# An attention stage on one Trainium2 core: casts, normalising, residual halves, the score maximum and the value quantisation placed elsewhere in the head

## The chip, the core and the metric

The kernel runs on one core of one Trainium2 chip. The metric is device time in microseconds (us) of one launch. A core has five engines with queues of their own: TensorE (PE in the profile; PEld are its weight loads), VectorE (DVE), ScalarE (ACT), GpSimd (POOL) and SyncE (SP), which here issues most DMAs.

## The reference

Two layers on x of 8 samples x 512 channels x 32x32 pixels, float32. The change touches layer 0 alone:

```python
h = group_norm(xf, gn_w, gn_b)                       # T = 1024 pixels
qkv = jnp.einsum('oc,bct->bot', qkv_w, h) + qkv_b[None, :, None]
q, k, v = jnp.split(qkv.reshape(b * 8, -1, T), 3, axis=1)     # 8 heads of 64 channels
q, k, v = fake_quant(q), fake_quant(k), fake_quant(v)  # 8 bits, one scale for a whole tensor:
#   clip(round(x / scale) + zp, 0, 255), then (xq - zp) * scale
w = jax.nn.softmax(jnp.einsum('bct,bcs->bts', q * s, k * s), axis=-1)
a = jnp.einsum('bts,bcs->bct', w, v).reshape(b, c, T)
a = jnp.einsum('oc,bct->bot', proj_w, a) + proj_b[None, :, None]
return (xf + a).reshape(b, c, *spatial)
```

Layer 1 (a 1x1 convolution to 1536 channels, a 5x5 depthwise one with 8x8 mixing, linear attention with 64 heads, a projection and batch norm with residual) follows and is the same before and after.

## The kernel before, in words

The stages run one after the other: `norm_and_qkv`, `quant_params`, `attention0`, `linear_attention`, `project_and_normalise`. Only `attention0` is touched. Its unit is a **sample** (8 of them: the first and the last unrolled, the six between in a loop of two), a sample is 8 **heads** `h`, a head 8 **steps** `j` of 128 key positions. Each engine runs a program of its own over the same (sample, head, step), and semaphores alone tie them together. In step j of head h:

- PE makes the transposed scores of tile j (`shifted`, L680, two matmuls 128x512 into one of two PSUM slots `ps_x`; three extra rows of an operand carry minus the row maximum), then weighs the values with the exponentials of the tile four steps back (`weigh`, L696, LAG = 4: 16 matmuls, high and low bf16 parts, into `ps_o`), then makes two half tiles of untransposed scores for a later head (`scores`, L658, into two PSUM halves `ps_s`), of which only the row maximum is wanted.
- ACT takes the exponential of the slot (`exp`, L828), POOL the bf16 remainder of it (`exp_lo`, L580, `remainder`), DVE two row maxima (`maxima`, L877). A slot of `ps_x` is written again when ACT has read it two tiles later; a half of `ps_s` when DVE has.
- The halves run ahead: in step j PE makes half tiles 2j + AHEAD and the next (of 16 in a head). When the 16 maxima of the next head are there, DVE reduces them and splits the result into three bf16 pieces (`max_pieces`, L884, L886, L888, before the maxima of step 5). PE turns the pieces into rows (`rows`, L671, behind step 6) and ACT copies them to the operand (`evac_rows`, L788).

Beside this, at fixed steps: `normalise` (DVE, L897 and L903, ahead of step 4: the finished head is divided by its sum; PE's `weigh` of the next head waits for it), `turn` (PE L706, ACT L794, step 1 of odd heads: two heads are transposed), `project` (PE L719 and L721, eight float32 matmuls of the previous sample's projection and two that add the residual x; behind step 3 of heads 1 to 7, and behind step 5 of head 7; none in the first sample, and the last sample's follow at the end), `evac_proj` (ACT, L802, twice), `residual_low` (DVE, L893, step 5: the low half of the result for layer 1), after which SP stores three tensors. Quantisation of the queries and keys of two heads (a pair): SP loads the pair once the integers of the pair before are made (`load_pair`, it waits for `q_int`), ACT scales both (`scale_pair`, L771, step 1 of odd heads), DVE clips both (`quantise`, L855, step 3 of odd heads), ACT makes bf16 integers (`integers`, L783, steps 5 and 7 of odd heads, 1 and 3 of even ones). The values of the next sample are quantised by DVE in three instructions (`quantise_v`, L863, L866, L872, step 1 of heads 2, 4 and 6). SP's queue in a sample is: values of the next sample, pair 2, store 0, pair 3, stores 1 and 2, pair 0 of the next sample, stores 3 and 4, pair 1, stores 5 to 7, residual x.

## Time and profile before

| | us |
|---|---|
| median of 3 runs (4060.53 to 4073.27) | 4072.51 |
| the profiled execution | 4073.54 |
| its span, first to last instruction | 4071.8 |
| granted clock of TensorE over the span, share of full | 0.948 |

How to read it: a row of a group names line, engine and operation, what it writes and reads, the number of instructions, busy us and the mean ns of one, then the engine's idle time before them and who ended it. PEclk is the share of TensorE's full clock that was granted; 1.0 is 2.4 GHz and 0.5 is 1.2 GHz. `attention0` lies between 588 and some 2,000 us. Line numbers in the rows are those of the kernel before.

### The profile page before, as it was taken

How to read it: one execution, taken by the hardware profiler on the slowest of the kernel's cores; microseconds unless marked ns; L12 is line 12 of the kernel's file. 1: busy time of each engine (PE TensorE's matmuls, PEld its weight loads, DVE VectorE, ACT ScalarE, POOL GpSimd, SP SyncE). 2: the span in 40 equal slices, each digit the busy share in tenths (PEclk: the TensorE clock that was granted, in tenths of full speed). 3: DMA queues.
4: the chain of work that ended last, by engine and by line, in shares of the span. 5: the costliest groups of instructions: out<-in, count | busy, mean ns of one | idle time of the engine just before them, and what ended most of it. 6: DMA issues, size and time to landing. Idle time of an engine off the chain costs nothing. (4 is left out here: it accounts for less than half of the span.)

```text
span 4071.8 us, 73190 instructions
## 1 busy us (share of the span) xinstructions
PE 3516.7 (86%) x29712; PEld 2095.8 (51%) x29712; DVE 2133.9 (52%) x2890; ACT 1639.5 (40%) x1646; POOL 1272.7 (31%) x910
## 2 busy tenths in 40 slices
PE   6999957887788788888869999999999999849991
PEld 3444424444444444444437776776677677624440
DVE  5666567777777777777213344254324633331114
ACT  4223236666666666666323223233323332211113
POOL 3011028777677767677400001001101100000001
PEclk9999978999999999999889999999999999979996
DMA  5333231112212121211288667767776786223337
GB/s 201 124 140 124 102 131 43 43 48 84 100 43 89 43 85 58 84 55 62 76 292 295 217 228 248 270 254 241 262 246 228 271 293 220 83 98 104 99 119 299
DMA packets 200286, 621.11 MB, mean 153 GB/s; under 512 B 22500, under 2 KB 78436, under 8 KB 172312
## 3 DMA queue, kind: packets, MB, share of 16 engines
q1 hardware_dynamic: 172016, 517.51, 36.5%
q0 software_dynamic: 27584, 98.57, 6.3%
q8 instruction: 242, 3.96, 0.4%
q14 instruction: 84, 0.69, 0.1%
q10 hardware_dynamic: 360, 0.37, 0.0%
HBM read 446.14 MB, written 169.86 MB: 151 GB/s over the span
## 5 line engine op out<-in xcount | busy, mean ns | idle before, releaser
L580 POOL TENSOR_TENSOR exp_lo<-exp 128x1024 bf16<-128x1024 f32 x512 | 1022.1, 2021 | 416.0 <-ACT exp L828 412.2
L877 DVE TENSOR_REDUCE max_parts<-ps_s 128x1 f32<-128x512 f32 x1024 | 653.5, 683 | 325.2 <-PE ps_s L658 316.7
L828 ACT ACTIVATE exp<-ps_x,score_scale 128x1024 f32<-128x1024 f32 x512 | 552.3, 1111 | 85.6 <-PE ps_x L680 80.9
L658 PE MATMUL ps_s<-k_int,q_int 128*128 128x512 bf16 x1024 | 365.0, 405 | 182.7 <-DVE max_parts L877 152.6
L1236 PE MATMUL ps_x<-rows_of_x,tap_band 64*64 64x256 f32 x7680 | 425.3, 379 | 0.9 <-issue 0.9
L1417 DVE STREAM_TRANSPOSE conv<-conv_of_x 128x1024 f32<-128x1024 f32 x96 | 184.7, 1925 | 420.3 <-ACT conv_of_x L1363 420.3
L1405 DVE STREAM_TRANSPOSE rows_of_x<-qkv 128x1024 f32<-128x1024 f32 x96 | 190.2, 1981 | 362.0 <-ACT qkv L1321 248.2
L1236 PEld LDWEIGHTS ps_x<-rows_of_x,tap_band 64*64 64x64 f32 x7680 | 315.7, 132 | 107.3 <-issue 3.1
L680 PE MATMUL ps_x<-q_int,k_int 128*128 128x512 bf16 x1024 | 327.8, 404 | 43.1 <-ACT exp L828 33.5
L696 PE MATMUL ps_o<-v_int,exp 128*128 128x65 bf16 x4096 | 332.0, 197 | 31.7 <-DVE o_t L903 29.5
L696 PEld LDWEIGHTS ps_o<-v_int,exp 128*128 128x128 bf16 x4096 | 301.5, 101 | 104.4 <-issue 46.3
L696 PE MATMUL ps_o<-v_int,exp_lo 128*128 128x65 bf16 x4096 | 331.5, 197 | 0.0
L1209 PE MATMUL ps_x<-x_high_in,w_qkv_high 128*128 128x512 f16 x768 | 293.6, 382 | 37.6 <-DVE w_qkv_low L1398 26.7
L696 PEld LDWEIGHTS ps_o<-v_int,exp_lo 128*128 128x128 bf16 x4096 | 282.8, 100 | 65.2 <-issue 12.1
L1209 PE MATMUL ps_x<-x_high_in,w_qkv_low 128*128 128x512 f16 x768 | 292.8, 381 | 0.0
L1209 PE MATMUL ps_x<-x_low_in,w_qkv_high 128*128 128x512 f16 x768 | 292.8, 381 | 0.0
L719 PE MATMUL ps_x<-o_c,w_proj 128*128 128x512 f32 x512 | 250.3, 635 | 46.1 <-ACT exp L828 42.2
L1321 ACT ACTIVATE qkv<-ps_x 128x1024 f32<-128x1024 f32 x96 | 98.3, 1024 | 449.3 <-PE ps_x L1209 449.3
L1363 ACT ACTIVATE conv_of_x<-ps_x 128x1024 f32<-128x1024 f32 x96 | 98.3, 1024 | 350.4 <-PE ps_x L1236 350.4
L658 PEld LDWEIGHTS ps_s<-k_int,q_int 128*128 128x128 bf16 x1024 | 88.6, 99 | 278.6 <-DVE max_parts L877 241.4
L1558 PE MATMUL ps_y<-att_high_in,w_proj_high 128*128 128x512 f16 x512 | 195.0, 381 | 34.9 <-DVE w_proj_low L1590 34.9
L1104 POOL DMA_DIRECT2D att_high_scr<-att_high_stage x64 | 34.8, 544 | 554.4 <-DVE att_low_stage L1449 553.9
(159 smaller groups left out, 5780.4 us busy)
## 6 DMA issues: line engine op xcount, KB each, us to landing
x_high_in<-x_high SPq DMA_DIRECT2D x96, 1024.0 KB, 5.1
x_low_in<-x_low SPq DMA_DIRECT2D x96, 1024.0 KB, 8.1
tap_band<-tap_table_scr SPq DMA_DIRECT2D x384, 170.0 KB, 3.5
qk_scr<-qkv_stage SPq DMA_DIRECT2D x64, 512.0 KB, 2.6
k_relu_t_scr<-k_relu_t POOLq DMA_DIRECT2D x64, 512.0 KB, 7.1
k_relu_t_back<-k_relu_t_scr SPq DMA_DIRECT2D x64, 512.0 KB, 7.6
v_scr<-qkv_stage SPq DMA_DIRECT2D x32, 512.0 KB, 2.6
q_pair<-qk_scr SPq DMA_DIRECT2D x32, 512.0 KB, 3.7
```

Of the source, the lines that this page charges most:

```text
L580: nc.gpsimd.tensor_tensor(ex_lo[j][:], ex[j][:], ex[j][:].bitcast(BF16)[:, 1::2], ALU.subtract).then_inc(lo_made, 1)
L658: nc.tensor.matmul(ps_s[half][:], qa[h % 4][:, i * P:(i + 1) * P], ka[h % 4][:, half * HALF:(half + 1) * HALF], start=True, stop=True).the ...
L680: last = nc.tensor.matmul(slot[:, half, :], ka[h % 4][:, j * P:(j + 1) * P], qa[h % 4][:, half * HALF:(half + 1) * HALF], start=True, stop ...
L696: last = nc.tensor.matmul(sums[:, i // 4, i % 4, :], lhsT, va[par][:, j, h, :], start=(j == 0 and i % 4 == 0 and not lo), stop=(j == NB - ...
L719: nc.tensor.matmul(slot[:, 0, :], w[:, t, ct * P:(ct + 1) * P], oc[par][:, t, cols], start=(t == 0), stop=False)
L828: nc.scalar.activation(ex[j][:], flat(xslot(b, key, first)[:]), ACT.Exp, scale=keep["score_scale"][:]).then_inc(x_evac, 1)
L877: nc.vector.tensor_reduce(part[h % 2][:, u // 2, u % 2:u % 2 + 1], ps_s[u % 2][:], AX.X, ALU.max).then_inc(s_max, 1)
L1209: last = nc.tensor.matmul(slot(key)[:, half, :], wt[u % 2][:, t, :], xt[m % 2][:, t, half * HALF:(half + 1) * HALF], start=(t == 0 and i = ...
L1236: last = nc.tensor.matmul(slot(key)[64 * h:64 * (h + 1), g, il * 256:(il + 1) * 256], lhsT, img[64 * g:64 * (g + 1), 16 * h + 2 * c + il, ...
L1405: nc.vector.transpose(img[:, :, b, 2:2 + SIDE].rearrange("p c y -> p y c"), pixels(raw[b % 2][:])).then_inc(img_made, 1)
L1417: nc.vector.transpose(pixels(cv[b % 2][:])[:, :, ::-1], rows.rearrange("p c y -> p y c")).then_inc(cv_made, 1)
L1558: last = nc.tensor.matmul(ps[n % BANKS][:], wt[:, t, ct * P:(ct + 1) * P], at[i % 2][:, t, :], start=(t == 0 and k == 0), stop=(t == KT - ...
```

## The change

- AHEAD is 8 instead of 6, so the last maxima of the next head fall into step 3.
- `max_pieces` is divided: DVE reduces (`max_of_parts`, step 3), POOL makes the two subtractions behind its remainder of step 3; PE's `rows`, still behind step 6, wait for POOL.
- `normalise` and `residual_low` move into step 3 behind the maxima; the residual half is that of the head before (that of head 5 is made in head 7, step 0; 6 and 7 in steps 5 and 7 of head 7).
- `scale_pair` is parted: q in step 7 of even heads, k in step 0 of odd ones. `quantise` is parted: q and k in steps 1 and 2 of odd heads, over 1,026 columns seen as 27x38 read and 19x54 written. All `integers` are made in step 3, ahead of `evac_proj`.
- `quantise_v` works in 4 parts of 1,024 columns, in steps 0, 1, 2 and 6 of heads 2, 4 and 6.

Its diff, cut to the changed lines (semaphore declarations left out):

```diff
@@ -440,7 +440,9 @@
     LAG = 4
-    AHEAD = 6
+    AHEAD = 8
+    WIDE = N + 2
+    VPARTS = 4
@@ -450,8 +452,8 @@
         identb = sb("identb", [P, P], BF16)
-        qf = sb("q_pair", [P, N])
-        kf = sb("k_pair", [P, N])
+        qf = sb("q_pair", [P, WIDE])
+        kf = sb("k_pair", [P, WIDE])
@@ -565,6 +569,8 @@
         nc.gpsimd.memset(zero_rows[:], 0.0)
+        for buf in (qf, kf):
+            nc.gpsimd.memset(buf[:, N:WIDE], 0.0)
@@ -579,10 +585,23 @@
+        def max_pieces(b, h):
...
+            pc, up = rests[h % 2], pieces[h % 2]
+            pool.wait_ge(max_ready, 8 * b + h + 1)
+            nc.gpsimd.tensor_tensor(pc[:, :, 1], pc[:, :, 0], up[:, :, 0], ALU.subtract).then_inc(rest_made, 1)
+            pool.wait_ge(rest_made, 8 * b + h + 1)
+            nc.gpsimd.tensor_tensor(pc[:, :, 2], pc[:, :, 1], up[:, :, 1], ALU.subtract).then_inc(split_max, 1)
...
+        max_pieces(0, 0)
...
             for h in range(HEADS0):
+                nb_, nh = (b, h + 1) if h < 7 else (b + 1, 0)
...
                     remainder(b, h, j, xnum(b, ("st", h, j), first) + 1)
+                    if j == 3 and not (last and h == 7):
+                        max_pieces(nb_, nh)
@@ -595,12 +614,12 @@
                 sp.wait_ge(q_int, 4 * g)
-            sp.dma_start(qf[:], io["qk_scr"][bass.ds(b, 1), hp].rearrange("a p n -> p (a n)")).then_inc(q_in, 16)
-            sp.dma_start(kf[:], io["qk_scr"][bass.ds(b, 1), 4 + hp].rearrange("a p n -> p (a n)")).then_inc(q_in, 16)
+            sp.dma_start(qf[:, 0:N], io["qk_scr"][bass.ds(b, 1), hp].rearrange("a p n -> p (a n)")).then_inc(q_in, 16)
+            sp.dma_start(kf[:, 0:N], io["qk_scr"][bass.ds(b, 1), 4 + hp].rearrange("a p n -> p (a n)")).then_inc(q_in, 16)
...
             if not (isinstance(b, int) and b == 0):
-                sp.wait_ge(v_round, b)
+                sp.wait_ge(v_round, VPARTS * b)
@@ -666,7 +685,7 @@
             free_x(n)
-            pe.wait_ge(max_ready, 8 * b + h + 1)
+            pe.wait_ge(split_max, 8 * b + h + 1)
@@ -689,7 +708,7 @@
                 if h == 0:
-                    pe.wait_ge(v_round, b + 1)
+                    pe.wait_ge(v_round, VPARTS * (b + 1))
@@ -765,11 +784,11 @@
     def _(act):
-        def scale_pair(g):
+        def scale_pair(g, m):
+            buf = (qf, kf)[m]
             act.wait_ge(q_in, 32 * (g + 1))
-            for m, buf in enumerate((qf, kf)):
-                nc.scalar.activation(buf[:], buf[:], ACT.Identity, bias=magic[:, 0:1],
-                                     scale=keep["qinv"][:, m:m + 1]).then_inc(q_scaled, 1)
+            nc.scalar.activation(buf[:, 0:N], buf[:, 0:N], ACT.Identity, bias=magic[:, 0:1],
+                                 scale=keep["qinv"][:, m:m + 1]).then_inc(q_scaled, 1)
@@ -780,7 +799,7 @@
             act.wait_ge(q_round, 2 * g + m + 1)
-            nc.scalar.activation(dst[h % 4][0:D0, :], src[e * D0:(e + 1) * D0, :],
+            nc.scalar.activation(dst[h % 4][0:D0, :], src[e * D0:(e + 1) * D0, 0:N],
@@ -805,11 +824,13 @@
         act.wait_ge(prep, 2)
-        scale_pair(0)
+        for m in range(2):
+            scale_pair(0, m)
...
                 integers(h, m, 0)
-        scale_pair(1)
+        for m in range(2):
+            scale_pair(1, m)
@@ -827,6 +848,12 @@
                                          scale=keep["score_scale"][:]).then_inc(x_evac, 1)
+                    if j == 3 and h % 2 == 1 and not (last and h >= 5):
+                        for m in range(2):
+                            integers(h + 3, m, 4 * b + (h + 3) // 2)
+                    if j == 3 and h % 2 == 0 and not (first and h == 0) and not (last and h == 6):
+                        for m in range(2):
+                            integers(h + 3, m, 4 * b + (h + 2) // 2)
@@ -835,12 +862,10 @@
                             evac_rows((h + 1) % 8, n, slot)
-                    if h % 2 == 1 and j == 1 and not (last and h >= 5):
-                        scale_pair(4 * b + (h + 3) // 2)
-                    if h % 2 == 1 and j in (5, 7) and not (last and h >= 5):
-                        integers(h + 3, j // 7, 4 * b + (h + 3) // 2)
-                    if h % 2 == 0 and j in (1, 3) and not (first and h == 0) and not (last and h == 6):
-                        integers(h + 3, j // 3, 4 * b + (h + 2) // 2)
+                    if h % 2 == 0 and j == 7 and not (last and h >= 4):
+                        scale_pair(4 * b + (h + 4) // 2, 0)
+                    if h % 2 == 1 and j == 0 and not (last and h >= 5):
+                        scale_pair(4 * b + (h + 3) // 2, 1)
@@ -848,16 +873,18 @@
     def _(dve):
-        def quantise(g):
...
-            for m, buf in enumerate((qf, kf)):
-                dve.wait_ge(q_scaled, 2 * g + m + 1)
-                nc.vector.tensor_scalar(buf[:], buf[:], keep["qlow"][:, m:m + 1], keep["qhigh"][:, m:m + 1],
-                                        ALU.max, ALU.min).then_inc(q_round, 1)
...
-        def quantise_v(b, par, stage, used):
...
-            flat_v = vf[:].rearrange("p j n -> p (j n)")
+        def quantise(g, m):
...
+            buf = (qf, kf)[m]
+            dve.wait_ge(q_scaled, 2 * g + m + 1)
+            nc.vector.tensor_scalar(buf[:].rearrange("p (a n) -> p a n", a=19), buf[:].rearrange("p (a n) -> p a n", a=27),
+                                    keep["qlow"][:, m:m + 1], keep["qhigh"][:, m:m + 1],
+                                    ALU.max, ALU.min).then_inc(q_round, 1)
...
+        def quantise_v(b, par, stage, i, used):
...
+            rows = slice(2 * i, 2 * i + 2)
+            flat_v = vf[:, rows, :].rearrange("p j n -> p (j n)")
@@ -869,7 +896,7 @@
                     dve.wait_ge(av_done, used)
-                nc.vector.tensor_scalar(va[par][:, :, :, 0:D0], vf[:].rearrange("p j (h c) -> p j h c", c=D0),
+                nc.vector.tensor_scalar(va[par][:, rows, :, 0:D0], vf[:, rows, :].rearrange("p j (h c) -> p j h c", c=D0),
@@ -877,15 +904,10 @@
-        def max_pieces(b, h):
+        def max_of_parts(b, h):
...
             dve.wait_ge(s_max, 128 * b + 16 * h + 16)
-            pc, up = rests[h % 2], pieces[h % 2]
-            ch.done(nc.vector.tensor_reduce(pc[:, :, 0], part[h % 2][:], AX.X, ALU.max, negate=True))
-            ch.wait()
-            ch.done(nc.vector.tensor_tensor(pc[:, :, 1], pc[:, :, 0], up[:, :, 0], ALU.subtract))
-            ch.wait()
-            nc.vector.tensor_tensor(pc[:, :, 2], pc[:, :, 1], up[:, :, 1], ALU.subtract).then_inc(max_ready, 1)
+            nc.vector.tensor_reduce(rests[h % 2][:, :, 0], part[h % 2][:], AX.X, ALU.max, negate=True).then_inc(max_ready, 1)
@@ -904,21 +926,25 @@
-        PRO = 2 + 2
+        PRO = 2 * VPARTS
         ch = Chain(dve, chain, 0, PRO)
-        quantise(0)
+        for m in range(2):
+            quantise(0, m)
...
             maxima(0, 0, u)
-        max_pieces(0, 0)
+        max_of_parts(0, 0)
...
         for stage in range(3):
-            quantise_v(0, 0, stage, None)
+            for i in range(VPARTS):
+                quantise_v(0, 0, stage, i, None)
...
             maxima(0, 1, u)
-        quantise(1)
+        for m in range(2):
+            quantise(1, m)
...
-        PER = 2 + 8 * 2 + 8
+        VSTEPS = (0, 1, 2, 6)
+        PER = 2 * VPARTS + 8
@@ -931,23 +957,26 @@
                 for j in range(NB):
-                    if j == LAG and not (first and h == 0):
-                        n_turn = None
-                        if ph % 2 == 0 and not (first and ph == 0):
-                            n_turn = xnum(b, ("turn", (h - 3) // 2 % 4), first) + 1
-                        normalise(8 * b + h - 1, ph, n_turn)
-                    if j == 5 and not (last and h == 7):
-                        max_pieces(nb_, nh)
...
                         maxima(*half)
-                    if j == 5 and h > 0 and not first:
-                        residual_low(h - 1, xnum(b, ("proj", h - 1)) + 1)
-                    if j == 7 and h == 7 and not first:
-                        residual_low(7, xnum(b, ("proj", 7)) + 1)
-                    if j == 3 and h % 2 == 1 and not (last and h >= 5):
-                        quantise(4 * b + (h + 3) // 2)
-                    if j == 1 and h in (2, 4, 6) and not last:
-                        quantise_v(b + 1, 1 - par, h // 2 - 1, None if first else 64 * b)
+                    if j == 3:
+                        if not (last and h == 7):
+                            max_of_parts(nb_, nh)
+                        if not (first and h == 0):
+                            n_turn = None
+                            if ph % 2 == 0 and not (first and ph == 0):
+                                n_turn = xnum(b, ("turn", (h - 3) // 2 % 4), first) + 1
+                            normalise(8 * b + h - 1, ph, n_turn)
+                    if not first:
+                        if j == (0 if h == 7 else 3) and h > 1:
+                            residual_low(h - 2, xnum(b, ("proj", h - 2)) + 1)
+                        if j in (5, 7) and h == 7:
+                            m = 6 + (j == 7)
+                            residual_low(m, xnum(b, ("proj", m)) + 1)
+                    if j in (1, 2) and h % 2 == 1 and not (last and h >= 5):
+                        quantise(4 * b + (h + 3) // 2, j - 1)
+                    if j in VSTEPS and h in (2, 4, 6) and not last:
+                        quantise_v(b + 1, 1 - par, h // 2 - 1, VSTEPS.index(j), None if first else 64 * b)
```

ACT at the end of an even head and in the odd head behind it (first sample; L783/L802 are the integers, L771/L790 the scaling, L788/L807 the rows). Before:

```order
L828 ACTIVATE exp<-ps_x,score_scale 128x1024 x3
L788 ACTIVATE q_int<-ps_x 3x1024
L828 ACTIVATE exp<-ps_x,score_scale 128x1024
L776 DMA q_int<-zero_rows 3x1024
L828 ACTIVATE exp<-ps_x,score_scale 128x1024 x2
L794 ACTIVATE o_c<-ps_x,q_scale 128x1024
L771 ACTIVATE q_pair<-q_pair,magic,q_inv 128x1024
L771 ACTIVATE k_pair<-k_pair,magic,q_inv 128x1024
L828 ACTIVATE exp<-ps_x,score_scale 128x1024 x4
```

Now:

```order
L849 ACTIVATE exp<-ps_x,score_scale 128x1024 x3
L807 ACTIVATE q_int<-ps_x 3x1024
L849 ACTIVATE exp<-ps_x,score_scale 128x1024
L790 ACTIVATE q_pair<-q_pair,magic,q_inv 128x1024
L795 DMA q_int<-zero_rows 3x1024
L849 ACTIVATE exp<-ps_x,score_scale 128x1024
L790 ACTIVATE k_pair<-k_pair,magic,q_inv 128x1024
L849 ACTIVATE exp<-ps_x,score_scale 128x1024
L813 ACTIVATE o_c<-ps_x,q_scale 128x1024
L849 ACTIVATE exp<-ps_x,score_scale 128x1024 x2
```

The scaling of q now stands at the end of the even head, ahead of the odd head's first exponential, and that of k behind this exponential; before, both stood together behind the transposed heads' copy (L794).

DVE in a head that quantises a part of the values (first sample; L877/L904 are the maxima, two in each step). Before:

```order
L877 TENSOR_REDUCE max_parts<-ps_s 128x1 x10
L863 TENSOR_SCALAR v_in<-v_in,q_inv 128x4096
L877 TENSOR_REDUCE max_parts<-ps_s 128x1 x4
L897 RECIPROCAL rden<-ps_o 128x8
L903 TENSOR_TENSOR o_t<-ps_o,rden 128x4x64 x2
L877 TENSOR_REDUCE max_parts<-ps_s 128x1 x2
L884 TENSOR_REDUCE max_rests<-max_parts 128x8
L886 TENSOR_TENSOR max_rests<-max_rests 128x8
L888 TENSOR_TENSOR max_rests<-max_rests 128x8
```

Now:

```order
L904 TENSOR_REDUCE max_parts<-ps_s 128x1 x10
L890 TENSOR_SCALAR v_in<-v_in,q_inv 128x1024
L904 TENSOR_REDUCE max_parts<-ps_s 128x1 x2
L890 TENSOR_SCALAR v_in<-v_in,q_inv 128x1024
L904 TENSOR_REDUCE max_parts<-ps_s 128x1 x2
L890 TENSOR_SCALAR v_in<-v_in,q_inv 128x1024
L904 TENSOR_REDUCE max_parts<-ps_s 128x1 x2
L910 TENSOR_REDUCE max_rests<-max_parts 128x8
L919 RECIPROCAL rden<-ps_o 128x8
L925 TENSOR_TENSOR o_t<-ps_o,rden 128x4x64 x2
L904 TENSOR_REDUCE max_parts<-ps_s 128x1 x6
L890 TENSOR_SCALAR v_in<-v_in,q_inv 128x1024
```

One instruction of 4,096 columns has become four of 1,024, three of them with only two maxima between; the two subtractions (L886, L888) are gone from this engine, and the division has moved next to the reduction.

POOL, which before had nothing but the remainders here (L580), now:

```order
L586 TENSOR_TENSOR exp_lo<-exp 128x1024 x4
L592 TENSOR_TENSOR max_rests<-max_rests 128x8
L594 TENSOR_TENSOR max_rests<-max_rests 128x8
L586 TENSOR_TENSOR exp_lo<-exp 128x1024 x8
L592 TENSOR_TENSOR max_rests<-max_rests 128x8
L594 TENSOR_TENSOR max_rests<-max_rests 128x8
```

The two subtractions stand behind the fourth remainder of each head.

## Rows read from the trace of the kernel before

**Rows 1.** page of the profile: the span

```profile
span 4071.8 us, 73190 instructions
```

**Rows 2.** samples 1 and (sum) 1 to 6: us, busy of PE PEld DVE ACT POOL, PEclk

```profile
736.90:915.30 178.40, 145.98 (x1457) 81.48 (x1456) 137.74 (x195) 116.38 (x118) 128.70 (x65) 0.95 0.13 46
...
sum 1089.90, PE 884.77 PEld 492.63 DVE 827.28 ACT 700.00 POOL 772.11; mean PE 147.46 PEld 82.11 DVE 137.88 ACT 116.67 POOL 128.68
```

**Rows 3.** same view: sample 0

```profile
587.70:736.90 149.20, 113.52 (x1318) 66.37 (x1319) 116.66 (x181) 103.64 (x98) 127.00 (x64) 0.87 0.12 43
```

**Rows 4.** waits of PE, samples 1 to 6: us in total, times, longest

```profile
PE ps_s L658 <- DVE max_parts L877: 122.1, 96, 3.3
PE ps_x L719 <- ACT exp L828: 39.1, 24, 2.3
PE ps_x L680 <- ACT exp L828: 22.1, 25, 1.3
```

**Rows 5.** timeline of PE, sample 2, head 2: start us, us, ...

```profile
1010.66 0.39 PE L658 MATMUL ps_s<-k_int,q_int 128*128 128x512 bf16 x1 [3.32 <-DVE max_parts L877]
1011.48 5.29 PE L719 MATMUL ps_x<-o_c,w_proj 128*128 128x512 f32 x8
...
1017.47 0.59 PE L680 MATMUL ps_x<-q_int,k_int 128*128 128x512 bf16 x2
...
1022.75 0.61 PE L671 MATMUL ps_x<-identb,max_rests 128*3 128x128 bf16 x8
```

**Rows 6.** timeline of DVE, same head

```profile
1005.89 4.11 DVE L866 TENSOR_SCALAR v_in<-v_in,q_low,q_high 128x4096 f32<-128x4096 f32 x1
```

**Rows 7.** stretch behind that wait, columns as in Rows 2

```profile
1011.48:1014.90 3.42, 3.42 (x6) 1.34 (x6) 1.81 (x5) 0.00 (x0) 2.12 (x2) 0.50 0.00 0
```

**Rows 8.** timeline of DVE, head 3 of sample 2, then head 0 of sample 4

```profile
1040.91 1.69 DVE L886 TENSOR_TENSOR max_rests<-max_rests 128x8 f32<-128x8 f32 x1
1042.63 1.82 DVE L888 TENSOR_TENSOR max_rests<-max_rests 128x8 f32<-128x8 f32 x1
...
1291.35 0.17 DVE L886 TENSOR_TENSOR max_rests<-max_rests 128x8 f32<-128x8 f32 x1
```

**Rows 9.** line 855: ns min/median/max of its two groups

```profile
L855 DVE TENSOR_SCALAR q_pair<-q_pair,q_low,q_high x32: 802/805/2077, 554.6 to 1890.9; 128x1024 f32<-128x1024 f32 x32
L855 DVE TENSOR_SCALAR k_pair<-k_pair,q_low,q_high x32: 805/2455/2458, 555.7 to 1891.6; 128x1024 f32<-128x1024 f32 x32
```

**Rows 10.** groups by form: xcount | busy us, mean ns | idle before us

```profile
L893 DVE TENSOR_TENSOR x_low_stage<-y_stage,x_high_stage 128x512 f16<-128x512 f32 x56 | 83.4, 1489 | 11.0 <-ACT x_high_stage L802 11.0
L328 DVE TENSOR_REDUCE high<-qkv_stage 128x1 f32<-128x1024 f32 x7 | 8.5, 1220 | 8.6 <-ACT qkv_stage L237 8.5
L580 POOL TENSOR_TENSOR exp_lo<-exp 128x1024 bf16<-128x1024 f32 x512 | 1022.1, 2021 | 416.0 <-ACT exp L828 412.2
L1092 POOL TENSOR_TENSOR tap_band<-tap_band,band_inside 128x80 f32<-128x80 f32 x96 | 31.1, 324 | 465.4 <-DMA tap_band<-tap_table_scr 448.6 <-DVE w_pointwise_blocks L1456 16.8
```

**Rows 11.** timeline of PE, head 3 of sample 2, full clock

```profile
1028.15 1.04 PE L706 MATMUL ps_x<-ident,o_t 128*128 128x128 f32 x8
1029.03 0.59 PE L680 MATMUL ps_x<-q_int,k_int 128*128 128x512 bf16 x2
...
1030.40 0.61 PE L680 MATMUL ps_x<-q_int,k_int 128*128 128x512 bf16 x2
...
1033.65 3.70 PE L719 MATMUL ps_x<-o_c,w_proj 128*128 128x512 f32 x8 [1.56 <-ACT exp L828]
...
1038.05 0.59 PE L680 MATMUL ps_x<-q_int,k_int 128*128 128x512 bf16 x2
```

**Rows 12.** timeline of ACT, end of head 0 and head 1 of sample 4

```profile
1295.00 2.12 ACT L828 ACTIVATE exp<-ps_x,score_scale 128x1024 f32<-128x1024 f32 x2
...
1300.68 1.24 ACT L771 ACTIVATE q_pair<-q_pair,magic,q_inv 128x1024 f32<-128x1024 f32 x1 [0.37 <-DMA k_pair<-qk_scr]
```

**Rows 13.** DMA issues from 1280 to 1300 us: KB each, median us to landing

```profile
k_pair<-qk_scr SPq DMA_DIRECT2D x1, 512.0 KB, 11.9
```

More of the change, by code:

```diff
@@ L489, in attention0 @@
         max_ready = sem("c_max_ready")
+        rest_made = sem("c_rest_made")
+        split_max = sem("c_split_max")
         x_ready = sem("c_x_ready")
```

## The prediction

> **What bounds the kernel now.** I began with the span [rows 1]: 4,071.8 us, of which the attention stage is the 1,400 us from 588 to some 1,988. Then busy time by stretch, one for each sample: the six samples of the loop take 1,089.9 us, 181.7 each, and PE is busy for 147.5 of them, POOL for 128.7, DVE for 137.9, ACT for 116.7 [rows 2]. No engine is full. PE is the nearest to it, and the next view, who PE waited for, says what keeps it from there: in the six samples 122.1 us for DVE's maxima, 39.1 and 22.1 for ACT's exponentials [rows 4]; that is 183.3 / 6 = 30.6 us in a sample.
>
> What PE must do in a sample at full clock comes from the timeline of an undisturbed stretch [rows 11]. One step (shifted scores, weighing, half tiles) lasts from 1029.03 to 1030.40, 1.37 us; a turn from 1028.15 to 1029.03, 0.88; a projection from 1033.65 to 1038.05, 4.40. The rows of the maximum take about 0.6 [rows 5]. So 64 x 1.37 + 8 x 0.6 + 4 x 0.88 + 8 x 4.4 = 87.7 + 4.8 + 3.5 + 35.2 = **131.2 us**. The other 50.5 of 181.7 are the 30.6 of waits above, about 9 of low clock (a granted 0.95 means 10% of the time at half clock, of which half is lost), and some 11 of waits too small or too scattered for those three rows.
>
> **Where the waits come from.** Three places. (1) The values: one instruction of 4.11 us on DVE [rows 6] keeps the maxima away, PE stands for 3.32 us, and then the projection takes 5.29 us instead of 3.70 [rows 5, 11]: the granted clock fell to 0.50, the 1.2 GHz level, for the 3.4 us behind a wait of 3.3 [rows 7]. (2) The pieces of the maximum: two subtractions of 8 columns that take 0.17 us each where POOL stands idle take 1.69 and 1.82 where it works [rows 8], as long as one of its remainders (2.0 us in the mean [rows 10]). DVE with two inputs in SBUF stands until POOL is through. (3) The scaling of a pair on ACT, two times 1.2 us one behind the other: the project waits 1.56 us for an exponential [rows 11]. The clipping of k behind it takes 2.45 in the median, and 0.80 at the least [rows 9].
>
> **The change, part by part, for one sample of the loop.**
>
> *Pieces to POOL.* Taken from DVE are 16 subtractions, 0.17 to 1.8 us each. On POOL there are 16 more; the nearest row is a subtraction of 80 columns, 0.32 us [rows 10], so about 0.3 each and 5 us in all, between 2 and 12. They stand in POOL's queue behind the remainder of step 3, and in front of that of step 4, for which PE's weighing of four steps later waits. PE has the projection of 4.4 us and three steps until it wants them: nothing for the path. POOL then has 128.7 + 5 = 134 us of work in a sample that I put at 166: that cover is good as long as a sample lasts over some 140.
>
> *Division and residual half into step 3.* DVE does them (0.2 + 2 x 0.42 us, and 1.49 in the mean [rows 10]) while PE projects for 4.4. Between them the maxima stood before. Left: head 0, which has no projection, where the weighing still waits some 1.8 us for the division, and head 7, where two residual halves stand outside a projection, 1.2 each: 1.8 + 2.4 = 4.2. SP's stores follow one half head later; they stand in its queue with the loads of the pairs, which now queue behind a store in heads 2, 4 and 6. A load takes some 5 us beyond its issue and has about 9: at the edge, taken as nothing, at most 1 us for each of three pairs.
>
> *Casts.* Integers in step 3 are 4 x 1.15 us in two heads, beside the projection: nothing. The scaling costs ACT 1.23 on either side of the odd head's first exponential. ACT needs 1.01 us for each exponential in a row (2.12 for two, 1.11 for one [rows 12]) where PE needs 1.37, so it can give back 0.36 in a step. From step 6 of the even head to the turn it has 1.0 of rows, 2.46 of scaling and 4 exponentials, 7.5 us, against PE's 4 x 1.37 + 0.6 = 6.1; one tile of slack takes off part of the 1.4, the copy of the turned heads adds to it. I take 1.5 us for each of 4 pairs: **6**. Behind each of 8 projections ACT's two copies hold the second tile by 0.25: **2**.
>
> *Clipping of q and k in 27x38 and 19x54.* If that makes DVE read through one port, it no longer waits for POOL, and takes what other 1,024-column work of one port takes, 1.22 us [rows 10] (bounds 0.8 and 2.45 [rows 9]). In step 1 the turn hides it; in step 2 what it delays are the maxima of step 3, for which nobody waits until the projection is over. Nothing on the path, at any of these values. The Trainium skill (VectorE: DVE Perf Modes, "What auto-detection actually checks") lets one source use both ports where the outermost dimensions are both even or equal; 27 and 19 are neither, so by it this part does what it says, and no row here has such a shape.
>
> *Values in 4 parts.* A part of 1,024 columns costs what the clipping of q or k cost: 0.80 alone, up to 2.45, 1.5 between the means (q 805 in the median, k 2455 [rows 9]). 12 parts now stand where 3 instructions stood. The part in step 2 is hidden like the clipping of k. Those in steps 0 and 1 are paid by PE, for its half tiles need the maxima 0.1 us before a step is over: 1.3 each. That in step 6 has the 0.6 of the rows beside it: 0.8. Three heads of 3.4: **10.2** (bounds: 3 x 1.5 and 3 x 6.5).
>
> *Half tiles 8 ahead.* It costs nothing and buys the three steps for POOL. That two buffers for maxima are one too few stays: in every second step the second half tile waits 0.2 us. 64 x 0.1, less where another wait covers it: **5**.
>
> *A new wait.* q is now scaled in step 7 of head 0. Its pair is loaded behind the values and the residual x, 4 MB, and landed 11.9 us after its issue [rows 13]: in sample 4 at 1300.68, where even the old place in head 1 waited 0.37 us for it [rows 12]. The new place is the end of the exponential of step 7 of head 0, 1295.00 + 1.1 = 1296.1 [rows 12]. ACT will stand for **4.6 us** there, and behind it the exponentials of head 1; PE stops at the turn. SP's queue is as before, so nothing brings the pair earlier.
>
> *Clock.* Waits of 3 us and more are left at that load alone; I take two stretches of 3.4 us at 0.50 instead of the 5 that 10% of 181.7 makes: 2 x 1.7 = **3.4** lost.
>
> **Sum.** 131.2 + 4.2 + 6 + 2 + 10.2 + 5 + 4.6 + 3.4 = 166.6 us in place of 181.7, 15.1 less, in six samples 91. Sample 0 took 149.2 at a clock of 0.87 [rows 3] and has no projection: the pieces and the scaling save 3.5 in each of 4 odd heads, the values in parts cost 2.5 more in each of three heads: 7 less. The last has no values to quantise and no load that waits; I give it 14 less. 91 + 7 + 14 = 112 us. From the profiled execution's 4,073.5 (1.0 above the median shown) that gives 3,961; I say **3,960**.
>
> **Rivals.**
> - *POOL's hold on DVE takes more than it did.* 12 parts meet POOL where 3 instructions met it. The Trainium skill (SBUF — State Buffer, "shared port pair") calls the pair a lock that whoever is first keeps for its whole instruction; rows 8 agree with 1.69 and 1.82 for 0.17. Worked from rows: if every part takes 2.45, and PE pays 2.3 in steps 0, 1, 2 and 6 alike, a values head costs 9.2 instead of 3.4, 17.4 more in a sample; with three 3.4 us stretches more of low clock (5.1), and 1 us for each load behind a store, 3, a sample is at 192, 10.5 above before: 6 x 10.5 + 15 for sample 0 - 14 = 64 slower, **4,137**. It decides from some 19 us a sample more than my sum. Against it: step 2 is covered, and k's wait came right behind q's. 7%.
> - *The load does not hold ACT*, because values and x land sooner or PE is no faster up to there: 4.6 + 1.7 less in six samples: **3,922**. With values parts near 0.8 (another 2 us a head, 6 a sample) 3,886. 20%.
> - *Half of it comes back*: parts at 2.2 in the three exposed places (5.7 more), pairs late by 1 us (3), one more low stretch (1.7): 10.4 x 6 = 62 back, **4,022**. 18%.
> - *The odd shape still uses both ports*: then q and k wait for POOL as before, 2.45 in steps that are covered: 0.5 a pair, 2 a sample, **3,973**. It lies in the forecast's case.
> - *The waits shift and the sum is nil*: 4,060 to 4,085. 6%.
>
> **How the numbers follow.** The forecast's case has 49%. The range takes in the second and third case with their bounds: 3,885 to 4,045. A measurement of this kernel can tell about 0.3%, 12 us, from no change. Faster by more than that: 49 + 20 + 18 = 87%; within it 6%; slower 7%.
>
> **What would show it.** In the profile after: the waits of PE for maxima fall from 20 us a sample to under 15; a sample of the loop lasts 160 to 172 us; L880 shows 1.1 to 1.3 us for both q and k; the parts of the values lie between 0.8 and 2.5; ACT stands 4 to 6 us before q in the first even head of each loop sample, and the low clock follows there; POOL's small subtractions take 0.1 to 0.6 us and PE's rows never wait for them. Wrong would be: parts of over 2.5 us, a remainder of over 2.5 us in the mean on POOL, or PE's rows waiting for POOL.

## The result, and the profile after

| | us |
|---|---|
| before, median of 4 (4,060.53 to 4,074.06) | 4,072.89 |
| changed, median of 4 (3,935.61 to 3,943.82) | 3,940.51 |
| ratio, 95% interval | 0.9683 (0.9664 to 0.9703) |
| forecast (range) | 3,960 (3,885 to 4,045) |

The change is 132 us faster where 112 were forecast. The page of the profiled execution (3,935.61 us), against [rows 1]:

```profile
span 3933.8 us, 73246 instructions
```

Busy time by stretch, columns as in [rows 2], sample 1 and the sum of samples 1 to 6, then sample 0:

```profile
734.70:893.70 159.00, 141.61 (x1460) 80.57 (x1456) 126.06 (x188) 117.08 (x117) 131.26 (x80) 0.98 0.16 52
...
sum 975.20, PE 854.79 PEld 485.71 DVE 763.68 ACT 703.36 POOL 792.77; mean PE 142.46 PEld 80.95 DVE 127.28 ACT 117.23 POOL 132.13
```

```profile
591.50:734.70 143.20, 111.99 (x1309) 65.51 (x1310) 112.89 (x173) 104.17 (x97) 128.26 (x79) 0.90 0.12 45
```

The six samples fell from 1,089.9 to 975.2 us, 162.5 each in place of 181.7; the granted clock from 0.95 to 0.98 in sample 1 [rows 2]. Sample 0 went from 149.2 to 143.2 [rows 3]. PE's waits in the six samples, against [rows 4]:

```profile
PE ps_s L677 <- DVE max_parts L904: 36.6, 96, 1.3
PE ps_x L725 <- ACT exp L849: 35.9, 23, 5.1
PE ps_x L699 <- ACT exp L849: 23.2, 30, 1.0
PE ps_o L715 <- DVE o_t L925: 9.8, 5, 2.1
```

The half tiles wait 36.6 us for DVE in place of 122.1, and no wait of the projection is left, where it stood 39.1 us for exponentials. In its place the turn now waits 35.9 us. The two sums are alike by chance: what holds ACT ahead of the turn is another thing, and stands in its own waits, same six samples:

```profile
ACT q_pair L790 <- DMA k_pair<-qk_scr: 38.9, 22, 5.0
```

Timeline of ACT and then of PE, heads 0 and 1 of sample 4, where before [rows 12] ACT waited 0.37 us, two exponentials and a turn later:

```profile
1242.93 1.24 ACT L790 ACTIVATE q_pair<-q_pair,magic,q_inv 128x1024 f32<-128x1024 f32 x1 [5.02 <-DMA k_pair<-qk_scr]
1244.08 1.09 ACT L849 ACTIVATE exp<-ps_x,score_scale 128x1024 f32<-128x1024 f32 x1
1245.07 1.23 ACT L790 ACTIVATE k_pair<-k_pair,magic,q_inv 128x1024 f32<-128x1024 f32 x1
```

```profile
1245.22 1.97 PE L725 MATMUL ps_x<-ident,o_t 128*128 128x128 f32 x8 [5.14 <-ACT exp L849]
```

ACT stands 5.02 us before the scaling of q, PE 5.14 before the turn, and the turn itself takes 1.97 us in place of 1.04 [rows 11]: the granted clock in that stretch is 0.50, the 1.2 GHz level.

The small groups: clipping (min/median/max ns), against [rows 9], then the first stage of the values in parts and the first subtraction on POOL:

```profile
L880 DVE TENSOR_SCALAR q_pair<-q_pair,q_low,q_high x32: 806/1204/2519, 555.9 to 1766.2; 128x1026 f32<-128x1026 f32 x32
L880 DVE TENSOR_SCALAR k_pair<-k_pair,q_low,q_high x32: 814/1935/2358, 557.0 to 1769.9; 128x1026 f32<-128x1026 f32 x32
```

```profile
L890 DVE TENSOR_SCALAR v_in<-v_in,q_inv x32: 748/1181/2115, 571.0 to 1603.8; 128x1024 f32<-128x1024 f32 x32
```

```profile
L592 POOL TENSOR_TENSOR max_rests<-max_rests x64: 197/202/655, 571.1 to 1826.3; 128x8 f32<-128x8 f32 x64
```

### The profile page after: what moved, and what is told of

Read it like the earlier page. It is cut to its first block and busy times, and to the rows that moved or that the text cites. A ratio compares the mean times of both kernels' runs of the same rounds, so it can differ in the third digit from the quotient of the medians.

```text
span 3933.8 us, 73246 instructions
## 1 busy us (share of the span) xinstructions
PE 3479.8 (88%) x29712; PEld 2084.4 (53%) x29712; DVE 2055.2 (52%) x2834; ACT 1643.4 (42%) x1646; POOL 1300.8 (33%) x1040
## 3 DMA queue, kind: packets, MB, share of 16 engines
q1 hardware_dynamic: 172016, 517.51, 37.9%
## 5 line engine op out<-in xcount | busy, mean ns | idle before, releaser
L904 DVE TENSOR_REDUCE max_parts<-ps_s 128x1 f32<-128x512 f32 x1024 | 655.9, 683 | 258.4 <-PE ps_s L677 250.7
L849 ACT ACTIVATE exp<-ps_x,score_scale 128x1024 f32<-128x1024 f32 x512 | 560.3, 1113 | 129.4 <-PE ps_x L699 120.5
L1350 ACT ACTIVATE qkv<-ps_x 128x1024 f32<-128x1024 f32 x96 | 98.4, 1025 | 449.5 <-PE ps_x L1238 449.5
L1392 ACT ACTIVATE conv_of_x<-ps_x 128x1024 f32<-128x1024 f32 x96 | 98.4, 1025 | 351.2 <-PE ps_x L1265 351.2
L738 PE MATMUL ps_x<-o_c,w_proj 128*128 128x512 f32 x512 | 232.4, 597 | 3.9 <-DMA x_res<-in_x 3.8
L237 ACT ACTIVATE qkv_stage<-ps_qkv,qk_bias 128x1024 f32<-128x1024 f32 x64 | 71.3, 1114 | 340.1 <-PE ps_qkv L190 340.1
```

Of the source, the lines that this page charges most:

```text
L738: nc.tensor.matmul(slot[:, 0, :], w[:, t, ct * P:(ct + 1) * P], oc[par][:, t, cols], start=(t == 0), stop=False)
L849: nc.scalar.activation(ex[j][:], flat(xslot(b, key, first)[:]), ACT.Exp, scale=keep["score_scale"][:]).then_inc(x_evac, 1)
L904: nc.vector.tensor_reduce(part[h % 2][:, u // 2, u % 2:u % 2 + 1], ps_s[u % 2][:], AX.X, ALU.max).then_inc(s_max, 1)
```

## The experiments

All are edits of the changed kernel unless said otherwise, in three groups of four kernels: e1 to e4, e5 to e8, and e9 to e11 with b1. Each group has its own runs of the kernel before (medians 4,069.5, 4,067.7, 4,070.6), and the ratios are to these; medians are of 4 runs. "The change" below is 3,940.5, 0.9683. A difference of two ratios is turned into us by 4,070. The interval of one ratio is 7 to 10 us to either side, in the second group 14, so a difference carries some 10 us, and 16 where the second group is in it.

| | edit | median | ratio (95%) | against the change |
|---|---|---|---|---|
| e1_v_whole | values in one instruction | 3,951.2 | 0.9712 (0.9695 to 0.9728) | +12 |
| e2_pieces_dve | subtractions on DVE | 3,977.8 | 0.9791 (0.9766 to 0.9815) | +44 |
| e3_casts_back | casts in old steps | 3,934.1 | 0.9674 (0.9658 to 0.9690) | -4 |
| e4_loads_first | SP's order | 3,887.8 | 0.9555 (0.9539 to 0.9571) | -52 |
| e5_plain_shape | 1,024 plain columns | 3,938.6 | 0.9683 (0.9648 to 0.9718) | 0 |
| e6_one_port | one-port clipping | 3,931.4 | 0.9668 (0.9635 to 0.9702) | -6 |
| e7_residual_back | residual in step 5 | 3,916.4 | 0.9631 (0.9597 to 0.9665) | -21 |
| e8_ahead_6 | 6 ahead | 3,942.7 | 0.9695 (0.9660 to 0.9730) | +5 |
| e9_spread_loads | e4, parts elsewhere | 3,853.9 | 0.9475 (0.9459 to 0.9491) | -85 |
| e10_loads_residual_back | e4 and e7 | 3,896.5 | 0.9577 (0.9561 to 0.9593) | -43 |
| e11_loads_casts_back | e4 and e3 | 3,937.6 | 0.9679 (0.9663 to 0.9695) | -2 |
| b1_pieces_alone | before, subtractions on POOL | 4,017.0 | 0.9874 (0.9858 to 0.9890) | before -51 |

### e4: the order of SyncE's queue

```diff
+                    load_pair(b, 2, 4 * b + 2)
                     if not last:
                         load_v(b + 1)
-                    load_pair(b, 2, 4 * b + 2)
...
-                    stores([0])
                     load_pair(b, 3, 4 * b + 3)
-                    stores([1, 2])
+                    stores([0, 1])
                     if not last:
                         load_pair(b + 1, 0, 4 * b + 4)
-                    stores([3, 4])
+                    stores([2, 3])
                     if not last:
                         load_pair(b + 1, 1, 4 * b + 5)
-                    stores([5, 6, 7])
+                    stores([4, 5, 6, 7])
```

> The changed kernel with SyncE's queue in another order alone: pair 2 ahead of the next sample's values, pairs 3, 0 and 1 each ahead of the store that becomes due in the same step. Theory (ACT stands 38.9 us before q in six samples because the pair lands late): most of it goes, part of it had slack, and two or three stretches of low clock go with it: 15 to 45 less, 3,895 to 3,925. Rival (PE has slack there, or x and the pairs fill the DMA engines in any order): 3,935 to 3,945.

52 us less, more than either. ACT's wait and PE's wait at the turn in its six samples, and that stretch (columns as in [rows 2]):

```profile
ACT q_pair L789 <- DMA k_pair<-qk_scr: 0.3, 1, 0.3
PE ps_x L724 <- ACT exp L848: 0.5, 1, 0.5
```

```profile
735.70:1663.90 928.20, 840.77 (x8737) 480.62 (x8734) 769.76 (x1128) 698.69 (x698) 804.94 (x480) 0.99 0.23 81
```

ACT's 38.9 us of waiting became 0.3, and PE's 35.9 at the turn 0.5: that wait of PE came from the late load. The granted clock of the loop went from 0.97 to 0.99, and PE was busy for 840.8 us in place of 854.8 with the same work. The six samples became 47.0 us shorter (975.2 to 928.2), about what these two come to together.

In the change the wait was of two kinds. One was forecast: pair 2 behind values and x, 4.7, 5.0, 1.1 and 3.4 us in head 0 of samples 2, 4, 5 and 6; samples 1 and 3 have none. The other is 0.8 to 2.8 us in heads 2, 4 and 6, in all 18 of them. For this kind: SP's timeline in the changed kernel, head 2 of sample 4, then the integers on ACT that make the pair due, and the residual half on DVE that the first store waits for:

```profile
1274.94 0.35 SPq L634 DMA_DIRECT2D x_scr<-y_stage  x1
1275.47 0.36 SPq L634 DMA_DIRECT2D x_high<-x_high_stage  x1
1275.93 0.40 SPq L634 DMA_DIRECT2D x_low<-x_low_stage  x1
1276.62 0.35 SPq L617 DMA_DIRECT2D q_pair<-qk_scr  x1
1277.16 0.35 SPq L618 DMA_DIRECT2D k_pair<-qk_scr  x1
```

```profile
1270.54 1.13 ACT L802 ACTIVATE k_int<-k_pair,magic 64x1024 bf16<-64x1024 f32 x1
```

```profile
1273.04 1.87 DVE L915 TENSOR_TENSOR x_low_stage<-y_stage,x_high_stage 128x512 f16<-128x512 f32 x1
```

The integers end at 1271.67, and with them the pair is due. But the store stands ahead of it and waits for the residual half, which ends at 1274.91; the store leaves at 1274.94, its three parts take SP 1.7 us, and the pair leaves at 1276.62, 4.9 us late. ACT starts on it at 1282.37, after a wait of 0.81: the rest of the 4.9 was slack. Before the change the residual half of that store came in the head before, and in the loop SP waited for the integers ahead of all 24 pairs; in the change it does so ahead of 6, those of head 0. SP's waits before, then in the change:

```profile
SPq L598 <- ACT k_int L783: 363.4, 24, 36.0
```

```profile
SPq L617 <- ACT k_int L802: 51.2, 6, 26.6
```

### e7 and e10: the residual halves

```diff
-                                if j == (0 if h == 7 else 3) and h > 1:
-                                    residual_low(h - 2, xnum(b, ("proj", h - 2)) + 1)
...
+                            if j == 5 and h > 0 and not first:
+                                residual_low(h - 1, xnum(b, ("proj", h - 1)) + 1)
...
```

> The changed kernel with the residual halves back in step 5 of the same head (7 in step 7 of head 7), everything else as changed. Theory (1.5 us of DVE beside the projection are free, in step 5 they are paid by the half tiles, 1.2 us in each of 7 heads, against which SyncE's stores no longer stand in front of a load that is due, some 3 us a sample): 3 to 6 us more in a sample, 3,955 to 3,980. Rival (the late stores cost as much as the place wins): 3,930 to 3,948.

> Loads first, as in e4, with the residual halves in step 5 again, as in e7. Theory (e7 was faster than the change only because its stores were out of the way of the loads; the place beside the projection itself is worth 1 us in each of 7 heads): 15 to 45 more than e4, 3,903 to 3,933. Rival (step 3 is no better a place, the gain of e7 was the place): 3,888 or less.

Both expectations missed in size, e7's in sign. Undoing the move is 21 us *faster*. ACT and PE in e7's six samples:

```profile
ACT q_pair L790 <- DMA k_pair<-qk_scr: 17.7, 5, 5.2
```

```profile
PE ps_s L677 <- DVE max_parts L904: 65.4, 137, 1.8
```

The half tiles pay for the residual as supposed (65.4 us in place of 36.6), but ACT's wait for pairs fell from 38.9 to 17.7, in 5 places, all in head 0, in place of 22: those behind stores are gone. With the loads first (e10 against e4) the place beside the projection is worth 9 us, the sign that the theory gives, under its 15, and no more than the uncertainty. So the move of the residual halves, as it was made, cost the change some 20 us, because of the queue that it left alone. The other half of e4's edit is seen between e7 and e10: where no store stands in the way, pair 2 ahead of the values is worth 22 us, uncertain by 16.

### e3 and e11: the casts

The edit puts the scaling of both into step 1 of odd heads, clipping into step 3, integers into 5 and 7 of odd heads and 1 and 3 of even ones.

> The changed kernel with scaling, clipping and integers of q and k back in their old steps. Theory (the casts cost ACT the project's wait and two late exponentials, 2.7 us in an odd head, but q then waits for no load, 6.5 us a sample of ACT's time in the trace of the change): net 0 to 8 us more in a sample, 3,945 to 3,990. Rival (the casts are the main gain): 4,000 or more.

> Loads first, as in e4, with scaling, clipping and integers in their old steps, as in e3. Theory (e3's q waited for no load, so the new order of SyncE gives it nothing, and the casts' new places are worth what e3 and e4 lie apart): 3,925 to 3,937, 40 to 50 more than e4. Rival (the casts' places are worth nothing at all): within 10 of e4.

In the change the new places are worth nothing: 4 us less without them, inside the uncertainty, and below both of e3's theories. PE and ACT in e3's six samples:

```profile
PE ps_x L738 <- ACT exp L849: 35.9, 24, 2.3
```

```profile
ACT q_pair L790 <- DMA k_pair<-qk_scr: 0.6, 1, 0.6
```

The project waits 35.9 us again, but ACT waits 0.6 us for pairs in place of 38.9. With the loads first the new places are worth 50 us (e11 against e4), as e11's first theory has it. Casts and queue are one change: either alone gives nothing, both together 50.

### e2 and b1: the subtractions of the maximum

> The changed kernel with the two subtractions of the maximum back on DVE, directly behind the reduction in step 3. Theory (each waits for a remainder on GpSimd, and they stand before the division): division and residual half end some 3 us later beside a projection of 4.4, so the weighing waits about 2 us in heads 1 to 7 and 3.5 in head 0 and in sample 0: 60 to 110 more, 4,000 to 4,050. Rival (beside the projection they would be hidden on DVE too, and the move to GpSimd was not needed): under 15 more.

> The kernel before with one part of the change alone: the two subtractions on GpSimd behind its remainder of step 4, the reduction on DVE where it was, half tiles 6 ahead. Theory (they kept the half tiles back up to 3.5 us where GpSimd works, in about half of the heads, and let the clock fall behind some): 1.7 us a head in the mean less what the rows wait for GpSimd, 50 to 90 less than before, 3,980 to 4,020. Rival (undoing it cost 36 us, and alone it is worth no more, since other waits take its place): 4,020 to 4,050.

e2's 44 lie between its theories. PE in its six samples (999.2 us in place of 975.2):

```profile
PE ps_s L665 <- DVE max_parts L892: 51.9, 104, 1.3
PE ps_o L703 <- DVE o_t L918: 34.4, 24, 5.1
```

The weighing waits 34.4 us for the division in place of 9.8, the half tiles 51.9 in place of 36.6. That is 40 us, in the place that the theory named; but the turn waits 21.2 in place of 35.9, and the six samples are 24.0 us longer. Of the rest, 11.9 us stand ahead of them, nearly all in sample 0, where no projection covers the division (it waits 32.0 us there in place of 21.0), as the theory had it too. Its sizes were too large: the two subtractions took 0.49 and 0.82 us in the mean in e2's loop; how often POOL was at work beside them was not counted. Alone on the kernel before (b1) the move gives 51 us, at the lower end of its theory. There the rows stand behind POOL:

```profile
PE ps_s L673 <- DVE max_parts L892: 63.8, 57, 3.3
PE ps_x L686 <- POOL max_rests L590: 38.8, 37, 1.3
```

The half tiles' wait fell from 122.1 to 63.8, and 38.8 of it came back as the rows' wait for POOL. Moved without time ahead of it, the split is a new wait.

### e8: half tiles 6 ahead

```diff
-    AHEAD = 8
+    AHEAD = 6
...
-                            if j == 3 and not (last and h == 7):
+                            if j == 4 and not (last and h == 7):
                                 max_pieces(nb_, nh)
```

(and the reduction back to the head of step 5.)

> The changed kernel with half tiles 6 ahead; the reduction of the maxima goes back to the head of step 5 and GpSimd's two subtractions behind its remainder of step 4. Theory (8 ahead buys GpSimd the time): PE's rows behind step 6 wait for GpSimd or GpSimd for DVE, under 1 us a head, 0 to 40 more: 3,940 to 3,980. Rival (6 ahead was enough): within 5 of the changed kernel. Second rival (8 ahead costs something, such as a cover lost): 10 less.

```profile
PE ps_x L690 <- POOL max_rests L594: 12.5, 37, 0.3
```

5 us, not to be told from none: the rows wait 37 times, 0.3 us at most, 12.5 us in all. In b1, with the same 6 ahead, they waited up to 1.3. What differs are the other parts of the change; which of them shortened this wait was not tried.

### e1 and e9: the values

> The changed kernel with the values quantised in one instruction of 4,096 columns in step 1 of heads 2, 4 and 6, as before the change. Theory (parts are cheaper, since one of them is covered and none lets the clock fall): the half tiles wait 3.3 us again and 3.4 us at the lower clock follow, 5 us a head in place of some 2.6, so 7.5 us more in a sample, 40 to 50 more in all: 3,980 to 3,990. Rival (four instructions meet GpSimd four times and lose what they win): 3,920 to 3,945.

12 us, a quarter of the theory and about the uncertainty. PE and ACT in e1's six samples, and that stretch:

```profile
PE ps_s L677 <- DVE max_parts L904: 55.6, 39, 2.7
PE ps_x L725 <- ACT exp L849: 19.2, 7, 5.1
```

```profile
ACT q_pair L790 <- DMA k_pair<-qk_scr: 18.2, 6, 5.0
```

```profile
730.80:1725.50 994.70, 870.41 (x8739) 491.05 (x8734) 725.81 (x1074) 700.17 (x697) 801.10 (x480) 0.95 0.21 73
```

The long instruction does cost the half tiles 19 us more (55.6 against 36.6), and single waits are up to 2.7 us long. Nearly all of it is given back at the turn (19.2 in place of 35.9), since the loads that were late in heads 2, 4 and 6 mostly are not late any more (ACT waits 18.2 us in place of 38.9); why they are in time was not followed. What is left is the clock, the other half of the theory: it is 0.95 in the loop in place of 0.97, PE is busy for 870.4 us in place of 854.8 with the same work, and the loop is 19.5 us longer. (The profiled execution is the slowest of e1's four; its span is 20.8 us longer than that of the change, not 12.) The timeline of DVE in the changed kernel shows the parts themselves:

```profile
1267.28 1.18 DVE L890 TENSOR_SCALAR v_in<-v_in,q_inv 128x1024 f32<-128x1024 f32 x1
1268.38 1.28 DVE L904 TENSOR_REDUCE max_parts<-ps_s 128x1 f32<-128x512 f32 x2
1269.58 1.18 DVE L890 TENSOR_SCALAR v_in<-v_in,q_inv 128x1024 f32<-128x1024 f32 x1
1270.68 1.28 DVE L904 TENSOR_REDUCE max_parts<-ps_s 128x1 f32<-128x512 f32 x2
```

1.18 us each, between two pairs of maxima.

e9 is e4 with the parts placed by what covers them:

```diff
-                VSTEPS = (0, 1, 2, 6)
+                VSTEPS = {0: (2, 6), 1: (3, 6)}
...
-                            if j in VSTEPS and h in (2, 4, 6) and not last:
-                                quantise_v(b + 1, 1 - par, h // 2 - 1, VSTEPS.index(j), None if first else 64 * b)
+                            if j in VSTEPS[h % 2] and h > 1 and not last:
+                                quantise_v(b + 1, 1 - par, h // 2 - 1, 2 * (h % 2) + VSTEPS[h % 2].index(j), None if first else 64 * b)
```

> Loads first, as in e4, and the 12 parts of the values at other places: steps 2 and 6 of heads 2, 4 and 6 and steps 3 (behind the residual half) and 6 of the heads behind them. Theory (parts in steps 0 and 1 are paid by PE, those in 2 and 3 are covered, those in 6 in part): 3 to 5 us less in a sample than e4, 3,855 to 3,875. Rival (beside the projection DVE has no room for one more, and the half tiles pay it in step 4): 3,880 or more.

3,853.9 us, 33 less than e4, 1 us under the theory's range, and below both kernels of the study:

```profile
PE ps_x L698 <- ACT exp L848: 26.4, 30, 1.0
PE ps_s L676 <- DVE max_parts L903: 23.3, 75, 1.5
```

The half tiles wait 23.3 us in place of e4's 37.9. That steps 0 and 1 were the dear ones, as the sum had it, fits this, but e9 also spreads the parts over twice as many heads, and the two were not tried apart. This is the fastest version found, 0.9475 of the kernel before.

### e5 and e6: the clipping of q and k

```diff
# e5
-  nc.vector.tensor_scalar(buf[:].rearrange("p (a n) -> p a n", a=19), buf[:].rearrange("p (a n) -> p a n", a=27),
+  nc.vector.tensor_scalar(buf[:, 0:N], buf[:, 0:N],
...
# e6
+        qr = [sb(f"pair_clipped{i}", [P, 25, 42]) for i in range(2)]
...
+  nc.vector.tensor_scalar(qr[m][:, :, 0:41], buf[:, 0:N + 1],
...
```

> The changed kernel with q and k clipped over 1,024 plain columns in place of 1,026 as 27x38 and 19x54. In the trace of the change the clipping took 0.81 to 2.5 us, as before, and less at its shortest than what 1,026 columns would take at one column a cycle of the fastest one-port row. Theory (both views are contiguous and were joined to one row of 1,026, so the odd shape changed nothing): the durations of the clipping stay as they are, 0.80 at the least and 1.9 in the median for k, and the time is 3,935 to 3,945. Rival (the shape keeps DVE from waiting in part): k's median goes to 2.4 and the time rises by 5 or more.

> The changed kernel with the clipping made so that the two sides cannot be joined or matched: it reads one row of 1,025 columns and writes 25 rows of 41 at a pitch of 42 into a buffer of its own; the integers read that buffer and write 1,025 columns. Theory (now DVE does read through one port): q and k take 1.1 to 1.3 us each, the longest too, whatever GpSimd does; the kernel's time moves by under 6 us, since the place is covered. Rival 1 (this form too waits for GpSimd): durations spread from 0.8 or 1.1 to over 2. Rival 2 (the place is not covered): 10 or more less.

Lines 880 of e5 and 881 of e6:

```profile
L880 DVE TENSOR_SCALAR q_pair<-q_pair,q_low,q_high x32: 804/1008/2473, 556.3 to 1768.8; 128x1024 f32<-128x1024 f32 x32
L880 DVE TENSOR_SCALAR k_pair<-k_pair,q_low,q_high x32: 805/1938/2412, 557.4 to 1772.5; 128x1024 f32<-128x1024 f32 x32
```

```profile
L881 DVE TENSOR_SCALAR pair_clipped<-q_pair,q_low,q_high x32: 1327/1333/1343, 555.1 to 1761.8; 128x1025 f32<-128x1025 f32 x32
L881 DVE TENSOR_SCALAR pair_clipped<-k_pair,q_low,q_high x32: 1332/1333/1335, 556.3 to 1765.5; 128x1025 f32<-128x1025 f32 x32
```

e5's durations spread as those of the change do: the odd shape did nothing. The views 27x38 and 19x54 of one contiguous buffer are the same 1,026 columns in the same order, so the likely reason is that each was joined to one row of 1,026 before the engine saw it. The rows cannot show this, for they give the columns as one product, in e6 too, where the 25 rows of 41 cannot be joined. If they were joined, the rule of the Trainium skill (VectorE: DVE Perf Modes, "What auto-detection actually checks") sees an even, equal dimension and lets the clipping use both ports. In e6 it sees 1,025 against 25, neither even nor equal, and by it the clipping uses one. The trace agrees as far as it goes: all 64 instructions take 1.33 us, whatever POOL does. It costs the kernel nothing and gives it 6 us at most, within the uncertainty: the place is covered.

## Why the prediction was right, and where it was not

- **PE's own work** was put at 131.2 us a sample. The step repeats in 1.35 us at full clock where nothing waits (1225.79 to 1227.14 in the timeline of the change), not 1.37; over 64 steps that is 1.3 us.
- **Waits for DVE's maxima**: forecast to fall from 20 us a sample under 15; they are 36.6 / 6 = 6.1, where the sum had 10.2 for the parts of the values and 5 for the second half tiles. In the loop a part took 1.33 us in the mean, not 1.5, which is the smaller share of the miss: what PE pays for a part was put too high. That the places of the parts matter is what e9 shows.
- **Subtractions on POOL**: 0.33 us in the mean over all first ones (0.20 in the median) where "about 0.3 each" was the estimate, and in the loop PE's rows do not appear among the waits: right. Their worth is shown by e2 (44 us, placed on DVE in step 3).
- **Scaling of q and k**: the forecast was 1.5 us a pair. With the wait for the load taken out (e4) the next scores follow the turn's start by 1.97 to 2.14 us in sample 5, against 0.88 [rows 11], so 1.1 to 1.3 us are left: near enough. But that this part is worth anything depends on the queue (e3, e11), which the prediction saw for one load in four only.
- **The step that failed** is what the loads of the pairs cost where they queue behind a store in heads 2, 4 and 6: "at the edge, taken as nothing, at most 1 us for each of three pairs". The queue and the heads were named rightly, the cost was not. It was 1.4 us in the mean, up to 2.8, in 18 places, 4.1 us a sample, and it more than ate the worth of the residual halves' move (e7). Its companion, 4.6 us in head 0 of each loop sample, has the right place and cause, but was read from one sample, and comes out at 4.7 and 5.0 in samples 2 and 4 and at 3.4, 1.1, nothing and nothing in the others, in the mean 2.4. Too much there makes up for half of too little here: forecast 4.6 for both, measured 38.9 / 6 = 6.5 a sample.
- **Clipping in an odd shape**: "reads through one port" was wrong, L880 took 0.81 to 2.5 us as L855 did, and the test named in the prediction (1.1 to 1.3 for both) failed. The rival with both ports has what happened, but its 12 us are too many: e6, where the clipping never waits for POOL, gains 0 to 6. The price was small because the cover was judged rightly.
- **Half tiles 8 ahead** "buys three steps for POOL": not needed in the finished kernel (e8), so not confirmed as a gain.
- **The sum**: the loop gave 114.7 us (91 forecast), sample 0 gave 6 (7), and the last, from its first exponential to its last, 21.3 (14). Against these, the first exponential of all comes 3.8 us later, at 591.49 against 587.66. Of that, 2.5 us are two more maxima and 12 parts in place of 3 instructions ahead of it on DVE, less the two subtractions; the prediction had nothing for them. The other 1.3 us are no work of the change: the last instruction on POOL ahead of the stage starts at 543.25 against 542.02 already.
- **Luck in the sum**: a loop sample was put at 166.6 us and took 162.5, but its terms are further off than that. The waits for the maxima were 9 us too high (15.2 against 6.1). On the other side, the rows of waits in the change (114.5 us in six samples), PE's own work and some 5 us for a clock of 0.97 leave about 9 us a sample unexplained. The prediction found 11 such us in the kernel before ("too small or too scattered") and carried no term for them into its sum; that these two misses nearly cancel is chance.
- The rival that ended slower, POOL holding DVE longer, did not come: no part took over 2.2 us, and POOL's remainders stayed at 2.01 us in the mean.

## What to carry to other kernels

When work is moved to an earlier or later step, list every queue on which something waits for it: here a residual half moved by half a head made a store late that stood in front of a load, and the cost was larger than the gain. Put what will be waited for (loads) ahead of what nobody waits for (stores) when both become due in the same step. Place short pieces of a busy engine's side work where the consumer of that engine's main work is busy with something else (here the projection), and not merely spread out.

## What was not expected of the hardware

- A DVE subtraction of 8 columns with two inputs in SBUF takes 0.17 us, or, beside GpSimd's remainders, up to 1.8 us [rows 8]; the same on GpSimd takes 0.20 in the median. For something this small the engine that is slower by itself is the faster place.
- A VectorE clipping of 1,024 float32 columns takes 0.81 us where GpSimd stands idle (as at 584.94 in the change), and up to 2.5 beside GpSimd's remainders; written so that its two sides cannot be joined it takes 1.33 us every time (64 of 64). The form that is slower at its best has the better worst case.
- With two 2 MB loads ahead of it, the second half of a 1 MB pair landed 11.1 us after its issue at 1231.85, and ACT started on the pair at 1242.93. With the values behind the pair, and the stores behind the others, ACT's wait all but vanished (0.3 us in six samples).
